# Counting passes a slot later, key parts a slot earlier, fused VectorE forms, one register load per expert tile

**Trace summary.** One profiled execution on the slowest core, in us unless ns is written; L12 is line 12 of the kernel. 1 busy time (PEld: TensorE's weight loads), 2 busy tenths in 40 slices (PEclk: granted clock), 3 DMA queues, 4 the chain that ended last, 5 costly groups with the idle time before them and its releaser, 6 DMA issues.

```text
span 431.9 us, 12427 instructions
## 1 busy us (share of the span) xinstructions
PE 337.8 (78%) x3727; PEld 267.0 (62%) x3727; DVE 271.2 (63%) x834; ACT 223.8 (52%) x550; POOL 233.7 (54%) x354
## 2 busy tenths in 40 slices
PE   7456988597959778797883499999876999988960
PEld 2123556375746546575662399898765998987850
DVE  7365998567897867897557255556552454443852
ACT  2221667475947638685661455555333565544440
POOL 7876152315564665764556247888762555545550
PEclk9655799888977959998786599999998999999995
DMA  4767436444552613420101556667555566658944
GB/s 135 165 203 219 128 104 174 61 136 148 153 144 68 186 38 107 147 77 22 34 22 52 151 166 174 188 179 210 163 143 156 169 185 174 175 167 253 339 173 147
DMA packets 57120, 63.01 MB, mean 146 GB/s; under 512 B 14109, under 2 KB 40116, under 8 KB 56896
## 3 DMA queue, kind: packets, MB, share of 16 engines
q1 hardware_dynamic: 49536, 49.42, 40.9%
q0 software_dynamic: 4320, 8.47, 5.7%
q10 hardware_dynamic: 3200, 4.33, 3.3%
HBM read 37.65 MB, written 11.88 MB: 115 GB/s over the span
## 4 chain that ended last, share of the span: by engine, by line
PE 38%; SPq 20%; DVE 13%; issue 11%; DMA 11%; POOL 4%; ACT 2%; DVEq 0%; POOLq 0%; ACTq 0%
PE smax L1225 7%; PE sexp L1234 7%; PE tail L1052 6%; DVE shift L1303 5%; DMA stacks<-dispatch_d 5%; SPq L512 4%; SPq L519 4%; PE smax L1008 4%; SPq L520 4%; DMA stacks<-kpart 4%; SPq L513 3%; PE feed L983 2%; SPq L413 2%; PE sexp L1016 2%; DVE shift L1309 2%
## 5 line engine op out<-in xcount | busy, mean ns | idle before, releaser
L1303 DVE TENSOR_REDUCE shift<-smax 128x4 f32<-128x512 f32 x128 | 85.1, 683 | 25.8 <-PE smax L1008 24.7
L847 ACT ACTIVATE probs<-sexp 128x512 f32<-128x512 f32 x128 | 71.9, 599 | 44.8 <-PE sexp L1016 44.7
L676 POOL DMA_INDIRECT dispatch_d<-rows_out,row_i x64 | 62.8, 981 | 58.1 <-DVE rows_out L1448 21.1
L1727 DVE TENSOR_TENSOR probs<-smax,b_cols 128x512 f32<-128x512 f32 x71 | 49.1, 692 | 58.9 <-PE smax L1225 44.7
L1225 PE MATMUL smax<-probs,w_ring 128*128 128x128 f32 x568 | 81.1, 287 | 6.0 <-ACT probs L949 2.3
L763 POOL DMA_INDIRECT result_d<-y_out,stacks x71 | 70.7, 996 | 27.5 <-issue 27.4
L1234 PE MATMUL sexp<-w_sb,probs 128*128 x568 | 78.7, 282 | 2.1 <-ACT probs L953 1.9
L1225 PEld LDWEIGHTS smax<-probs,w_ring 128*128 128x128 f32 x568 | 70.9, 196 | 12.9 <-issue 11.6
L1234 PEld LDWEIGHTS sexp<-w_sb,probs 128*128 128x128 f32 x568 | 69.6, 193 | 5.5 <-issue 4.0
L953 ACT ACTIVATE probs<-probs 128x512 f32<-128x512 f32 x71 | 44.7, 630 | 40.6 <-DVE probs L1727 40.0
L1008 PE MATMUL smax<-stacks 64*128 64x128 bf16 x512 | 48.6, 237 | 19.9 <-DVE shift L1303 9.7
(11 more groups left out here) (207 smaller groups left out, 530.1 us busy)
## 6 DMA issues: line engine op xcount, KB each, us to landing
w_ring<-w_t_dram SPq DMA_DIRECT2D x71, 256.0 KB, 3.0
stacks<-kpart SPq DMA_DIRECT2D x48, 128.0 KB
stacks<-qpart SPq DMA_DIRECT2D x42, 128.0 KB
stacks<-dispatch_d SPq DMA_DIRECT2D x71, 65.0 KB, 2.6
stacks<-result_d ACTq DMA_DIRECT2D x12, 256.0 KB, 4.5
ctx<-ctx_t_dram SPq DMA_DIRECT2D x8, 256.0 KB, 3.0
w_sb<-w_t_dram SPq DMA_DIRECT2D x8, 256.0 KB, 3.8
out_dram<-xs SPq DMA_DIRECT2D x8, 256.0 KB, 4.2
```

The lines of the kernel that those rows point to most:

```text
L676: nc.gpsimd.indirect_dma_start(out=dispatch_d, out_offset=bass.IndirectOffsetOnAxis(ap=row_i[r % RR][:, k, b:b + 1], axis=0), in_=rows_out ...
L847: nc.scalar.activation(dst, sexp[hp][:], ACT.Exp).then_inc(exp_done, 1)
L1303: nc.vector.tensor_reduce(shift4[n % 2][:, hp, 0, 4 * m:4 * m + 4], smax[hp][:], AX.X, ALU.max, negate=True).then_inc(max_taken, 1)
L1727: nc.vector.tensor_tensor(biased[i].rearrange("p (c t) -> p c t", c=FC), up_ps[i].rearrange("p (c t) -> p c t", c=FC), bias, ALU.add).then ...
```

**Timings so far.**

| | us |
|---|---|
| time before, median of 3 | 432.83 (427.78 to 434.06) |
| profiled execution, its own time | 433.62 |
| span of the profiled execution | 431.9 |
| TensorE busy, 3727 matmuls | 337.8 (78%) |
| VectorE busy | 271.2 (63%) |
| ScalarE busy | 223.8 (52%) |
| GpSimd busy | 233.7 (54%) |

**Reference program.**

```python
x = x + _L0_xattn_ref(_layernorm(x), ctx_1024, mask, mask, Wq, Wkv, Wc)
xf = _layernorm(x).reshape(-1, 128)
logits = jnp.einsum('td,ed->te', xf, router_w)
top_vals, top_idx = jax.lax.top_k(logits, 2)
probs = jax.nn.softmax(top_vals, axis=-1)
for e in range(8):
    w = jnp.sum(jnp.where(top_idx == e, probs, 0.0), axis=-1)
    h = gelu(jnp.einsum('td,fd->tf', xf, w1[e]) + b1[e])
    out = out + w[:, None] * (jnp.einsum('tf,df->td', h, w2[e]) + b2[e])
x = x + out
```

**Patch.** Four things are changed.

1. `rank` on TensorE moves from the end of slot 4r+13 to slot 4r+14, behind the second half of the scores (for the last of the six rounds to the end of slot 33), and `row_ranks`, `chosen_ranks`, `row_numbers` and `row_indices` on VectorE move with it; the shares are computed ahead of the ranks. Sends begin a slot later, two per slot.
2. The second and third key part are made and loaded one slot earlier.
3. VectorE's two-operand operations between SBUF tiles become `scalar_tensor_tensor` with a neutral scalar.
4. A region is 8192 rows instead of 4224, so the expert is in the upper bits of the tile's start. The sync engine loads one register per tile and derives the expert by shift and mask; the rows' DMA is issued first, and the weights' DMA behind it, for all tiles.

```diff
-SEND_COUNT = {34: ((5, 2),), 35: ((5, 3),), 36: ((5, 3),)}
+SEND_COUNT = {35: ((5, 3),), 36: ((5, 3),)}
 for _r in range(5):
-    for _s, _count in ((14, 1), (15, 3), (16, 2), (17, 2)):
-        SEND_COUNT[4 * _r + _s] = ((_r, _count),)
+    for _s in range(15, 19):
+        SEND_COUNT[4 * _r + _s] = ((_r, 2),)
+SEND_COUNT[34] = ((4, 2), (5, 2))
...
-REGION = TOKENS + P
+REGION_BITS = 13
+REGION = 1 << REGION_BITS
+IDLE = 8 * REGION - P
...
                 g = feeding(s, 4)
                 if g is not None:
+                    load_part(g, 1, "k")
                     load_part(g, 0, "q")
                 g = feeding(s, 3)
                 if g is not None:
-                    load_part(g, 1, "k")
+                    load_part(g, 2, "k")
                     load_part(g, 1, "q")
                 g = feeding(s, 2)
-                if g is not None:
-                    load_part(g, 2, "k")
-                g = feeding(s, 1)
                 if g is not None:
                     load_part(g, 2, "q")
...
             def load_tile(t, r, reuse):
+
+                if t >= WRING:
+                    sp.wait_ge(up_done, t - WRING + 1)
                 if reuse:
                     sp.wait_ge(y_sent[r], ring_count(t - TRING, r))
-                at = sp.value_load(start_of[0:1, t:t + 1], min_val=0, max_val=EXPERTS * REGION)
+                at = sp.value_load(start_of[0:1, t:t + 1], min_val=0, max_val=IDLE)
                 sp.dma_start(xg[r], dispatch_d[bass.ds(at, P), :]).then_inc(xg_loaded[r], 16)
-
-            def load_w1(t, r):
-
-                if t >= WRING:
-                    sp.wait_ge(up_done, t - WRING + 1)
-                e = sp.value_load(expert_of[0:1, t:t + 1], min_val=0, max_val=EXPERTS - 1)
-                sp.dma_start(w1_ring[r][:], w1_t.rearrange("p e f -> p (e f)")[:, bass.ds(e * FF, FF)]).then_inc(w1_loaded[r], 16)
+                sp.dma_start(w1_ring[t % WRING][:], w1_t.rearrange("p e f -> p (e f)")[:, bass.ds(((at >> REGION_BITS) & (EXPERTS - 1)) * FF, FF)]
+                             ).then_inc(w1_loaded[t % WRING], 16)
...
             sp.wait_ge(table_steps, FIRST_STEPS)
-            for t in range(AHEAD):
-                load_w1(t, t)
             for r in range(SPLIT - RR, SPLIT):
                 rows_gone(sp, r)
...
# GpSimd: the third key part
+                g = feeding(s, 4)
+                if g is not None:
+                    split_low(g, krest, kpart, k_split)
                 g = feeding(s, 3)
-                if g is not None:
-                    split_low(g, krest, kpart, k_split)
-                g = feeding(s, 2)
...
# ScalarE: the second key part
+                g = feeding(s, 5)
+                if g is not None:
+                    split_k_rest(g)
                 g = feeding(s, 4)
                 if g is not None:
-                    split_k_rest(g)
                     split_q_rest(g)
...
# TensorE
                 scores(m, e, 3)
+                ranked = routing(s, 14)
+                if ranked is not None and ranked < SPLIT - 1:
+                    if ranked == 0:
+                        pe.wait_ge(ranks_set, 2)
+                    pe.wait_ge(attn_copied, a + 1)
+                    rank(ranked)
...
-                r = routing(s, 13)
-                if r is not None and r < SPLIT:
-                    if r == 0:
-                        pe.wait_ge(ranks_set, 2)
-                    pe.wait_ge(attn_copied, a + 1)
-                    rank(r)
+                if s == 33:
+                    rank(SPLIT - 1)
...
# VectorE, one of eleven operations that change form
-                nc.vector.tensor_tensor(whole[:, :, 1, :], whole[:, :, 0, :], high[:, :, 0, :], ALU.subtract).then_inc(shift_split, 1)
+                nc.vector.scalar_tensor_tensor(out=whole[:, :, 1, :], in0=whole[:, :, 0, :], scalar=1.0, in1=high[:, :, 0, :],
+                                               op0=ALU.mult, op1=ALU.subtract).then_inc(shift_split, 1)
...
-                if tops is not None:
-                    row_ranks(tops)
+                if ranked is not None and ranked < SPLIT:
+                    row_ranks(ranked)
```

More of the change, by code:

```diff
@@ L69 @@
 VW = 16
-COPY_STEP, TOP_STEP, PICKED_STEP, RANK_STEP, ROUTE_STEPS = 2, 9, 14, 15, 21
+COPY_STEP, TOP_STEP, PICKED_STEP, RANK_STEP, ROUTE_STEPS = 2, 9, 14, 18, 21
 PAD_CONSTS = 5
@@ L238, in xattn_ffn @@
         mask_d = nc.dram_tensor("mask_d", [GROUPS, GT], BF16, kind="Internal").ap()
-        dispatch_d = nc.dram_tensor("dispatch_d", [EXPERTS * REGION + P, ROW], F32, kind="Internal").ap()
+        dispatch_d = nc.dram_tensor("dispatch_d", [EXPERTS * REGION, ROW], F32, kind="Internal").ap()
         result_d = nc.dram_tensor("result_d", [TOPK * TOKENS, D], F32, kind="Internal").ap()
@@ L341, in xattn_ffn @@
         out_stored = sem("out_stored")
-        assert EXPERTS == GROUPS
+        assert EXPERTS == GROUPS and IDLE == EXPERTS * REGION - P and REGION >= TOKENS + 3 * P
         neg = bf16_parts(-1e9)
@@ L506, in _ @@
                     sp.wait_ge(consts_made, PAD_CONSTS)
-                    sp.dma_start(dispatch_d[EXPERTS * REGION:, :], pad_row[:]).then_inc(idle_rows_stored, 16)
+                    sp.dma_start(dispatch_d[IDLE:, :], pad_row[:]).then_inc(idle_rows_stored, 16)
             def load_tile(t, r, reuse):
+                if t >= WRING:
+                    sp.wait_ge(up_done, t - WRING + 1)
                 if reuse:
                     sp.wait_ge(y_sent[r], ring_count(t - TRING, r))
-                at = sp.value_load(start_of[0:1, t:t + 1], min_val=0, max_val=EXPERTS * REGION)
+                at = sp.value_load(start_of[0:1, t:t + 1], min_val=0, max_val=IDLE)
                 sp.dma_start(xg[r], dispatch_d[bass.ds(at, P), :]).then_inc(xg_loaded[r], 16)
-            def load_w1(t, r):
-                if t >= WRING:
-                    sp.wait_ge(up_done, t - WRING + 1)
-                e = sp.value_load(expert_of[0:1, t:t + 1], min_val=0, max_val=EXPERTS - 1)
-                sp.dma_start(w1_ring[r][:], w1_t.rearrange("p e f -> p (e f)")[:, bass.ds(e * FF, FF)]).then_inc(w1_loaded[r], 16)
+                sp.dma_start(w1_ring[t % WRING][:], w1_t.rearrange("p e f -> p (e f)")[:, bass.ds(((at >> REGION_BITS) & (EXPERTS - 1)) * FF, FF)]
+                             ).then_inc(w1_loaded[t % WRING], 16)
             def store_pad(e):
@@ L539, in _ @@
                     sp.wait_ge(table_steps, TABLE_STEPS)
-                load_w1(t, t % WRING)
                 if t == FIRST:
@@ L727, in _ @@
                     scale_rows(g)
-                g = feeding(s, 3)
+                g = feeding(s, 4)
                 if g is not None:
                     split_low(g, krest, kpart, k_split)
-                g = feeding(s, 2)
+                g = feeding(s, 3)
                 if g is not None:
@@ L903, in _ @@
                     exp(e, 0)
+                if s == 34:
+                    share_ratio(SPLIT - 1)
                 g = feeding(s, 6)
@@ L921, in _ @@
                 r = routing(s, 14)
-                if r is not None and r < SPLIT:
+                if r is not None and r < SPLIT - 1:
                     share_ratio(r)
@@ L1150, in _ @@
                         pe.wait_ge(k_split, 6)
-                    r = routing(s, 14)
-                    if r is not None:
+                    r = routing(s, 15)
+                    if r is not None and r < SPLIT:
                         routed(pe, r, RANK_STEP)
@@ L1313, in split_rest_of @@
                 dve.wait_ge(shift_split, 2 * n + 1)
-                nc.vector.tensor_tensor(whole[:, :, 2, :], whole[:, :, 1, :], high[:, :, 1, :], ALU.subtract).then_inc(shift_split, 1)
+                nc.vector.scalar_tensor_tensor(out=whole[:, :, 2, :], in0=whole[:, :, 1, :], scalar=1.0, in1=high[:, :, 1, :],
+                                               op0=ALU.mult, op1=ALU.subtract).then_inc(shift_split, 1)
             def take_denoms(n):
@@ L1339, in moments2_sums @@
                 dve.wait_ge(ln2_stats, at.stop)
-                nc.vector.tensor_tensor(sums2[:, at, :], stats2[:, at, 1:3], stats2[:, at, 4:6], ALU.add).then_inc(ln2_moments, 1)
-                nc.vector.tensor_tensor(mean_diff2[:, at], stats2[:, at, 1], stats2[:, at, 4], ALU.subtract).then_inc(ln2_moments, 1)
+                nc.vector.scalar_tensor_tensor(out=sums2[:, at, :], in0=stats2[:, at, 1:3], scalar=1.0, in1=stats2[:, at, 4:6],
+                                               op0=ALU.mult, op1=ALU.add).then_inc(ln2_moments, 1)
+                nc.vector.scalar_tensor_tensor(out=mean_diff2[:, at], in0=stats2[:, at, 1], scalar=1.0, in1=stats2[:, at, 4],
+                                               op0=ALU.mult, op1=ALU.subtract).then_inc(ln2_moments, 1)
             def moments2_var(r):
@@ L1349, in moments2_var @@
                 dve.wait_ge(ln2_moments, 4 * r + 4)
-                nc.vector.tensor_tensor(var2[:, at], moment2[:, at], diff_sq2[:, at], ALU.add).then_inc(ln2_var, 1)
```

(62 more changed lines are left out.)

**Outcome.** New time over old: 0.922, so faster.

The changed kernel takes 399.23 us (median of 4 runs, 394.26 to 399.57); the kernel before takes 433.44 us (median of 4, 427.78 to 439.15). The ratio is 0.922, 95% interval 0.910 to 0.935. The profiled execution took 399.26 us. Ratios and intervals are formed from the fast runs of each kernel alone (within 1.5% of its fastest), while the medians in us are of all its runs.

The account below looks back on a forecast made before the run. The sync queue was taken to bound the expert tiles, and waits on the chain the attention, with VectorE's maxima and TensorE close behind. The sum was 432.8 - 20 - 11, about 402 us, range 388 to 416.

Parts of the forecast that it names:

- the register term: Expert tiles: one register load fewer per tile on the sync queue was forecast to save 20 us.
- the attention's: Attention: fewer waits at counting passes, late key parts and held subtractions were forecast to save 11 us.
- The sync queue sets the tiles' pace: Expert tiles: weight loads issued 2.21 us apart, TensorE needing 2.02 us; with one register load fewer, some 1.6 us.
- 71 tiles at 0.19 us less: Expert tiles: pace left to TensorE gives 13 us; open latencies and eight pad stores about 10 us more.
- The first weights behind the rows cost 1 to 2 us: Start of the expert tiles: the first weights now follow the rows, a one-time cost of 1 to 2 us.
- The attention gains 11 us, half of what the waits add up to, since VectorE and TensorE are close behind: Attention: at most 10 us of counting-pass waits plus 12 us of late key parts and held subtractions, half taken.
- the half: Attention: only half of the added waits was counted, 11 us, because VectorE's maxima and TensorE are close behind.
- The 2.94 us subtraction of VectorE: Attention: a tiny subtraction took 2.94 us while GpSimd was busy; perhaps two such were counted among the waits.
- GpSimd becomes the tiles' limit and the time ends at 436 us: Strongest rival, expert tiles: GpSimd's scattering limits, weight loads held, first tile delayed, 436 us; within 2% had chance 0.06.

**Why the prediction was right.**

Predicted were 402 us (388 to 416) and faster; measured were 399.23 us against 433.44 us. The main cause is the sync queue's second register load per tile: taking it away alone brought the kernel from 435.65 to 418.84 us, and putting a second load back into the changed kernel brought that from 399.23 to 415.49 us. The other half comes from the attention, whose last score maximum ended 18.2 us earlier. The total was closer than its terms, and that is luck in part: the register term was 3 us too large, the attention's 6 to 7 us too small.

**The sync queue sets the tiles' pace: right, and nearly right in size.** Counted were 20 us; the part alone measured 16.8 us. Two register loads and two issues took the queue 2.21 us per tile, against 2.02 us that TensorE needs when rows are there. With one load less a turn is 1.83 us. Estimated were 1.6 us; the working given for it takes off all of a 1.1 us half-turn but the 0.34 us of the issue, which would make 1.45 us. The half that lost its load still took 0.68 us in the changed kernel (rows issued at 322.55 us, weights at 323.23 us). Even so the turn is under TensorE's pace: in the changed kernel the rows of the 34th tile are asked for 10.2 us before TensorE starts it, in the kernel before 3.9 us.

**71 tiles at 0.19 us less: the wrong way to count it.** The first 25 tiles gained 1.1 us in all, since TensorE, which also routes the last rows there, took 57.20 / 25 = 2.29 us for each, longer than the queue's turn, and was busy for 54.75 of 57.20 us. The ten tiles behind them, where eight pad stores fall into the same queue, gained 6.8 us: a turn with a pad store took 3.40 us before (299.88 to 303.28 us), and the rows of the 26th tile were asked for only 5.3 us ahead of its start, where the changed kernel was 11.5 us ahead. The last 35 gained 7.9 us, 0.23 us each. In the changed kernel VectorE's work on the tile table stands between the tiles of that middle stretch: four operations of 0.83 to 0.89 us for which the chain leaves TensorE.

**The first weights behind the rows cost 1 to 2 us: wrong, nothing was seen.** With the register part alone the first tile started at 243.51 us, before at 243.56 us. Something else holds the first tile back: the chain reaches it through GpSimd's and ScalarE's work on the last rows. Only with a second register load put back into the changed kernel does the chain reach the first tile through the weights' load (2.82 us), and even there it starts at 220.71 us, no later than in the changed kernel (225.53 us).

**The attention gains 11 us, half of what the waits add up to, since VectorE and TensorE are close behind: the half was the step that failed.** Counted were 10 us of waits ahead of the counting passes and 12 us for two late key parts and two held subtractions (two times 3.88 and 2.94 us are 13.6 us), and half of the 22 us was taken. The last score maximum ended 18.2 us earlier. Putting the counting passes back cost 5.8 us by the time and 8.7 us by the last maximum in the trace; putting the key and query parts back cost 8.8 us and 10.9 us. The two together, 14.6 us by the time and 19.6 us in the traces, are about the whole gain, so the two moves hardly overlapped: the pair was worth near the 22 us, not half. The counting pass stood in TensorE's queue ahead of the next batch's scores, and waited for VectorE's marking of the picked rows; a slot later the operand is there (in the changed kernel marked by 120.20 us, counted from 123.03 us). With the key parts earlier, the batch that took 9.74 us before took 4.31 us.

The prediction has no term for TensorE's clock, and that is a good part of what the half left out. TensorE's idle time up to the last maximum fell by 12.3 us, close to the 11 us forecast; the other 5.9 us is its own work, 160.2 us before and 154.3 us after, at a mean granted clock of 0.84 and 0.87. With the counting passes put back TensorE was idle for 5.1 us more and busy for 3.7 us more, at 0.84 again. No run changed the clock alone. In the kernel before, from the held subtraction on (119.26 to 124.30 us), TensorE was busy for 2.80 of 5.04 us. Then its granted clock fell to 0.50, the lower of its two levels (1.2 GHz), for some 10 us, in which the wait at the counting pass falls too. The changed kernel's held comparison was followed by a low stretch of some 3.4 us, in which TensorE was busy throughout. The clock stands behind the instruction counts in each line (before, then after):

```profile
124.30:134.50 10.20, 7.72 (x76) 4.87 (x73) 7.19 (x29) 3.52 (x9) 6.20 (x13) 0.50 0.17 45
```

```profile
117.10:120.50 3.40, 3.40 (x22) 1.82 (x21) 3.26 (x17) 0.76 (x2) 1.88 (x2) 0.50 0.31 90
```

What the low level costs, from the chain before: the 32 value products of a batch in such a stretch, and in the next one at full clock:

```profile
131.69 1.86 PE tail L1052 x32
...
143.08 1.01 PE tail L1052 x32
```

**The 2.94 us subtraction of VectorE: counted as a loss that the change removes, and it was not removed but moved.** VectorE is held while GpSimd runs its operations one after another, in whichever form the VectorE operation is written. In the changed kernel the operation that is held is the comparison at the head of a slot. VectorE's timeline there (start us, us, engine, line, operation):

```profile
113.14 2.42 DVE L1382 SCALAR_TENSOR_TENSOR tmp<-logits,top 128x32 f32<-128x32 f32 x1
115.59 0.19 DVE L1388 SCALAR_TENSOR_TENSOR tmp<-tmp,iota 128x32 f32<-128x32 f32 x1
```

and GpSimd's:

```profile
113.22 1.17 POOL L581 TENSOR_TENSOR ctx_m<-ctx,kmask 128x512 f32<-128x512 f32 x1
114.34 1.16 POOL L606 TENSOR_TENSOR qpart<-qrest,qpart 128x512 bf16<-128x512 f32 x1
```

The comparison, fused, ends when the second of the two GpSimd operations ends; an operation of the same size right behind it takes 0.19 us. The subtraction's mean fell from 348 to 216 ns with all four parts, to 199 ns with the parts moved and the old forms; it stayed at 349 ns with the fused forms alone and was 375 ns with only the parts put back: the move of the parts did it. The fused forms alone measured 435.77 us against 434.40 us (ratio 1.0105, 1.0042 to 1.0167), and the changed kernel without them 395.87 us, so no gain from them is seen. Nor do the traces of the changed kernel show a loss: with a second register load put back, which keeps the fused forms and touches only the tiles, the first tile started at 220.71 us, and without the fused forms at 220.54 us. In the profiled execution of the changed kernel it started at 225.53 us; there TensorE's granted clock was 0.77 from 181 to 196 us, against 1.00 in the other two. Why it fell in that one is open; another of its four runs took 394.26 us.

The Trainium skill, SBUF — State Buffer, section "Who interferes with whom", says that a VectorE instruction with two SBUF inputs contends with a GpSimd instruction that reads SBUF, and that the ports the two share are an exclusive lock. The trace agrees (2.42 us for a 0.19 us operation), for the fused form as for the two-operand form: both have two SBUF inputs.

**GpSimd becomes the tiles' limit and the time ends at 436 us: did not happen.** In the last 35 tiles GpSimd was busy for 44.73 of 77.10 us after, 43.92 of 85.00 us before.

**What to carry to other kernels.**

When a queue only issues transfers, count its turn per tile, register loads and all, against the turn of the engine it feeds, and do so stage by stage: here a turn that was 0.2 us longer than TensorE's pace of 2.02 us cost nothing in the first 25 tiles, where TensorE had other work, and each pad store in the same queue lengthened a turn from 2.21 to 3.40 us. A small operation that stands in an engine's queue and waits for another engine holds all that stands behind it; moving it to where its operand is already there removes the wait. Look at the granted clock around such waits as well: here the work behind them ran at 0.50, so part of what a wait cost came as slower work. Where VectorE is held by GpSimd, move the work in time; rewriting the operation with the same two inputs in another form did not help here.

**What the runs showed of the hardware.**

- A turn of the sync queue with two register loads and two transfers took 2.21 us, with one load 1.83 us; an issue itself took 0.34 us.
- VectorE's held operation waited out two GpSimd operations in a row, 1.17 and 1.16 us, without getting its turn between them: 2.42 us for an operation of 0.19 us, and 2.95 us in the kernel before, where GpSimd's issue of an indirect transfer was still running ahead of the two.
- With two register loads and the rows loaded ahead of the weights, a turn took 2.28 us and the tiles 176.2 us from the first to the last; with the weights ahead, 2.21 us and 170.7 us. What of this is the order is not separated.
- Thirty-two value products took 1.86 us at a granted clock of 0.50 and 1.01 us at 1.00.
